# Expert tiles of a routed feed-forward layer: rows loaded by a transposing transfer in place of TensorE transposes

## Chip, core and metric

The kernel runs on one core of one Trainium2 chip. The metric is the device time of one execution in microseconds (us), by its median over runs.

## What is computed

Two layers, each added to its input: a graph product after a layer norm, then a feed-forward layer with one shared expert and eight routed ones, of which each token takes two.

```python
x = x + (adj @ (layernorm(x) @ gw) + gb)        # (64, 128, 128), per graph
xn = layernorm(x)                               # 8192 tokens of 128
shared = gelu(xn @ W1s + b1s) @ W2s + b2s       # 128 -> 512 -> 128
rw = softmax(xn @ Wr); topw, topi = top_k(rw, 2); topw = topw / topw.sum()
mask = sum(one_hot(topi) * topw)                # (token, 8 experts)
priv = gelu(xn @ W1p[e] + b1p[e]) @ W2p[e] + b2p[e]     # for each expert e
x = x + shared + sum_e(mask[e] * priv[e])
```

## The kernel before

Every engine has its own program, written out in order; semaphores join them. There are three stages.

*Stage one (to about 253 us)* goes over 16 groups of four graphs, with the steps of up to six groups interleaved. It computes the graph layer, the shared expert and the router, and packs each token's normalized row as two float16 halves, a high and a low part (128 values each, so 512 bytes), followed by two 4-byte words: the weight of the expert and the number of the row that its result goes to. GpSimd (POOL) scatters each row twice, into the regions of its two experts in the HBM tensor `routed_rows` (line 506). A row there has 130 words.

*Stage two* goes over 71 tiles of 256 routed rows, each of one expert (`tile_steps`, line 421). A step works on four tiles at once, `tx, t0, t1, t2`, each one behind the one before it; with t the tile of `t0`, these are t+1, t, t-1 and t-2, and step t is named by it. Steps are written out for the first eight and the last ones, and loop in between, where the semaphores' values are in registers. In tile numbers:

- SyncE (SP, lines 352 to 386) issues, in order: `load_rows` of a tile (line 357, into one of four buffers `rows`, two rows a partition, 130 KB), then `load_w2` (line 366, a copy of the expert's second weights and bias within SBUF, 320 KB, into one of four buffers `w2_t`), then the same for the next tile. Before each `load_rows` it waits until PE has turned tile t-4 (`t_x_turned`) and POOL has copied its weights and numbers (`t_meta`), and it loads the tile's row number from a table into a register; before each `load_w2` it waits for `t_y_b` of tile t-4.
- PE (TensorE): six up matmuls (line 957), the four transposes of the next tile (`turn_x`, line 943, into a PSUM bank), six up matmuls, then 24 down matmuls of tile t-1 (line 972). The up matmuls read `xT`, which DVE (VectorE) copies out of the bank (line 1378).
- ACT (ScalarE): for each half of the hidden layer a gelu (line 717) and its float16 high part (line 720), and between the two halves `y` of tile t-2, result times weight in two instructions (line 730), which waits for the scatter of tile t-4.
- DVE: the copy into `xT` (1378), the low part of each half (1382), and result plus bias of tile t-1 (1392).
- POOL: waits for `y` of tile t-2, scatters it by two indirect transfers into `routed_parts` (line 527, numbers from `meta`), then copies weights and numbers of tile t out of `rows` into `meta` (line 535).

*Stage three (from about 488 us)* loads the two parts of each token (line 396), adds them and stores the output.

`wait_apart` (line 251) puts each wait into an instruction of its own ahead of the next one, with an increment of a spare semaphore after it where the value is in a register.

Of the kernel before, what the change touches and what calls it, by code (L numbers as in the profile page):

```python
# [28 lines left out]
F16 = mybir.dt.float16  # L29
I32 = mybir.dt.int32  # L30
# [11 lines left out]
TILE = 256  # L42
# [5 lines left out]
ROW = D + 2  # L48
# [47 lines left out]

def build(nc, x, adj, gw, gb, wr, w1s, b1s, w2s, b2s, w1p, b1p, w2p, b2p, out):
    routed = nc.dram_tensor("routed_rows", (SPARE + SPARE_TILES * TILE, ROW), F32, kind="Internal").ap()
    parts = nc.dram_tensor("routed_parts", (RANKS * TOKENS + PADS * TILE, D), F32, kind="Internal").ap()

    with ExitStack() as ctx:
# [70 lines left out]
        tile_row = sb("tile_row", [1, TILES], I32)  # L172

        tile_w, tile_word = sb("tile_w", [1, TILES], I32), sb("tile_word", [1, TILES], I32)
        rows = sb("rows", [128, 4, 2, ROW])
        w2_t = sb("w2_t", [128, 4, 2 * F + 2 * D], F16)
        y_b = sb("y_b", [128, 2, 2, D])
        meta = sb("meta", [128, 4, 2, 2])
# [1 line left out]
        part_t = sb("part_t", [128, SLOTS, RANKS, BLOCK, D])  # L180

        row32 = row[:, :, :, :, :].bitcast(I32)
        rows16 = rows[:, :, :, :].bitcast(F16)
        rows32 = rows[:, :, :, :].bitcast(I32)
        meta32 = meta[:, :, :, :].bitcast(I32)
        pad32 = pad[:, :, :, :].bitcast(I32)

# [12 lines left out]
        def bank_y(slot):  # L200
# [6 lines left out]
        s_adj_in = [sem(f"adj_loaded{n}") for n in range(2)]  # L207
        s_scattered = [sem(f"rows_scattered{n}") for n in range(2)]
        s_spare, s_padded = sem("spare_written"), sem("padding_written")
        s_rows_in = [sem(f"rows_loaded{n}") for n in range(4)]  # L210
        s_w2_in = [sem(f"w2_copied{n}") for n in range(4)]
        s_y_out = [sem(f"y_scattered{n}") for n in range(2)]
        s_part_in = [sem(f"parts_loaded{n}") for n in range(SLOTS)]
# [21 lines left out]

        s_counts, s_table, s_chain = sem("counts_done"), sem("table_ready"), sem("table_steps")
        s_pad_at = sem("padding_rows_ready")
        (t_x_turned, t_xT, t_up, t_gelu, t_hhi, t_hlo, t_down, t_y_b, t_y) = (sem(n) for n in (
            "tile_x_turned", "tile_xT", "tile_up", "tile_gelu", "tile_h_high", "tile_h_low", "tile_down",
            "tile_y_with_bias", "tile_y"))  # L240
        t_meta = sem("tile_meta")
        s_part_sum, s_sum = sem("part_sum"), sem("sum_ready")

        def w16_at(base, layer, part, c):
# [29 lines left out]
        def _(sp):  # L274
# [76 lines left out]

            def load_rows(t, col):

                wait_apart(sp, (t_x_turned, t.number - 3))
                wait_apart(sp, (t_meta, t.number - 3))
                at = sp.value_load(tile_row[0:1, col], min_val=0, max_val=SPARE + (SPARE_TILES - 1) * TILE)  # L356
                sp.dma_start(rows[:, t.slot4, :, :],
                             routed[bass.ds(at, TILE), :].rearrange("(p a) r -> p a r", a=2)).then_inc(
                                 s_rows_in[t.slot4], 16)

            def load_w2(t, col):

# [71 lines left out]
        def _(pool):  # L434
# [87 lines left out]

            def tile_step(tx, t0, t1, t2):
                if t2:
                    wait_apart(pool, (t_y, t2.done))
                    for a in range(2):
                        pool.indirect_dma_start(  # L527
                            parts, bass.IndirectOffsetOnAxis(ap=meta32[:, t2.slot4, a, 1:2], axis=0),
                            y[:, t2.slot, a, :], None).then_inc(s_y_out[t2.slot], 16)
                if t0:  # L530

                    wait(s_rows_in[t0.slot4], (t0.quarter + 1) * 16)
                    wait(s_y_out[t0.slot], (t0.half - 1) * 32)
                    wait_apart(pool, (t_y, t0.number - 3))
                    pool.tensor_copy(meta32[:, t0.slot4, :, :], rows32[:, t0.slot4, :, D:D + 2]).then_inc(t_meta, 1)  # L535

            tile_steps(pool, tile_step)

# [10 lines left out]
        def _(act):  # L549
# [162 lines left out]
            def tile_step(tx, t0, t1, t2):  # L712
                def unit(u):
                    n = t0.number * 2 + u + 1
                    wait(t_up, n)
                    wait(t_hlo, n - 2)
                    act.activation(h[:, u, :], banks[:, 4 + u, :], ACT.Gelu, scale=1.0 / (XS * WS)).then_inc(t_gelu, 1)  # L717
                    wait(t_gelu, n)
                    wait(t_down, t0.number - 1)
                    act.activation(h16[:, t0.slot, 0, u, :], h[:, u, :], ACT.Copy, scale=HS).then_inc(t_hhi, 1)  # L720

                if t0:
                    unit(0)
                if t2:

                    wait(t_y_b, t2.done)
                    wait(s_y_out[t2.slot], t2.half * 32)
                    wait(t_meta, t2.done)
                    for a in range(2):
                        last = act.activation(y[:, t2.slot, a, :], y_b[:, t2.slot, a, :], ACT.Copy,  # L730
                                              scale=meta[:, t2.slot4, a, 0:1])
                    last.then_inc(t_y, 1)
                if t0:
                    unit(1)
# [13 lines left out]
        def _(pe):  # L748
# [186 lines left out]
            pe.wait_ge(s_w2lo, EXPERTS + 1)  # L935
            pe.wait_ge(s_w2hi, EXPERTS + 1)

            def turn_x(t):
                wait(s_rows_in[t.slot4], (t.quarter + 1) * 16)
                wait(t_xT, t.number)  # L940
                for a in range(2):
                    for b in range(2):
                        mm = pe.transpose(bank_x[:, b, a * 128:(a + 1) * 128],  # L943
                                          rows16[:, t.slot4, a, b * D:(b + 1) * D], ident16[:, :])
                mm.then_inc(t_x_turned, 1)

            def tile_step(tx, t0, t1, t2):
                if tx and not t0:
                    turn_x(tx)
                if t0:  # L950
                    at = pe.value_load(tile_w[0:1, bass.ds(t0.number, 1)], min_val=0, max_val=(EXPERTS - 1) * WSPAN)
                    wait(t_xT, t0.done)
                    for u in range(2):
                        wait(t_gelu, t0.number * 2 + u - 1)
                        for v in range(2):
                            for m, (a, b) in enumerate(PARTS):
                                mm = pe.matmul(banks[:, 4 + u, v * TILE:(v + 1) * TILE], w16_at(at, 0, a, 2 * u + v),  # L957
                                               xT[:, t0.slot, b, 0:TILE], start=m == 0, stop=m == 2)
                        mm.then_inc(t_up, 1)
                        if tx and u == 0:  # L960
                            turn_x(tx)
                if t1:
                    bank = bank_y(t1.slot)[:, 0:2 * D]
                    wait(s_w2_in[t1.slot4], (t1.quarter + 1) * 16)
                    wait(t_y_b, t1.number - 1)
                    for p in range(2):
                        for c in range(C):
                            if p == 0 and c % 2 == 0:
                                wait(t_hlo, t1.number * 2 + c // 2 + 1)
                            for m, (a, b) in enumerate(PARTS):  # L970
                                at = c % 2 * TILE + p * 128
                                mm = pe.matmul(bank[:, p * D:(p + 1) * D], h16[:, t1.slot, b, c // 2, at:at + 128],  # L972
                                               w2_t[:, t1.slot4, a * F + c * D:a * F + (c + 1) * D],
                                               start=c == 0 and m == 0, stop=c == C - 1 and m == 2)
                    mm.then_inc(t_down, 1)
# [5 lines left out]
        def _(dve):  # L981
# [390 lines left out]


            def tile_step(tx, t0, t1, t2):
                if tx:
                    wait(t_x_turned, tx.done)
                    wait(t_up, (tx.number - 1) * 2)
                    dve.tensor_copy(xT[:, tx.slot, :, 0:TILE], bank_x[:, :, 0:TILE]).then_inc(t_xT, 1)  # L1378

                def low(u):  # L1380
                    wait(t_hhi, t0.number * 2 + u + 1)
                    dve.scalar_tensor_tensor(out=h16[:, t0.slot, 1, u, :], in0=h[:, u, :], scalar=HS,  # L1382
                                             in1=h16[:, t0.slot, 0, u, :], op0=ALU.mult,
                                             op1=ALU.subtract).then_inc(t_hlo, 1)

                if t0:
                    low(0)
                if t1:

                    wait(t_down, t1.done)  # L1390
                    wait(t_y, t1.number - 1)
                    dve.scalar_tensor_tensor(out=y_b[:, t1.slot, :, :],  # L1392
                                             in0=bank_y(t1.slot)[:, 0:2 * D].rearrange("p (a d) -> p a d", a=2),
                                             scalar=1.0 / (HS * WS),
                                             in1=w2_t32[:, t1.slot4:t1.slot4 + 1, F:F + D].to_broadcast([128, 2, D]),
                                             op0=ALU.mult, op1=ALU.add).then_inc(t_y_b, 1)
                if t0:
                    low(1)
# [32 lines left out]
```

## Time and profile before

| | us |
|---|---|
| median of 3 runs | 527.71 |
| lowest, highest | 527.1, 531.13 |
| profiled execution, span | 528.2 |
| TensorE busy | 417.6 (79%) |
| ScalarE busy | 373.2 (71%) |
| GpSimd busy | 366.2 (69%) |
| VectorE busy | 352.6 (67%) |

The profile page gives the span of its one execution, from the first instruction to the last, and no other time of it. In the trace SPq is SyncE's instruction stream, in which a DMA_DIRECT2D row is the issue of a transfer and not the transfer; PEld is TensorE's weight load. A number in brackets is idle time of the engine before the row and, after the arrow, what ended it. The granted clock is 1.00 at 2.4 GHz and 0.50 at 1.2 GHz.

### The profile page before, as it was taken

Reading aid. Unit: us, or ns where it says so; the run is one execution under the profiler, and the core shown is the slowest. Engines: PE = TensorE matmul, PEld = TensorE weight load, DVE = VectorE, ACT = ScalarE, POOL = GpSimd, SP = SyncE. Lnnn points to the kernel's source line nnn. Section 1 sums busy time; section 2 is a strip of 40 time slices with the busy share of each in tenths; the row PEclk is TensorE's granted clock in tenths of the full one; section 3 lists DMA queues with packets and bytes.
Section 4 is the critical chain, followed back from the end, with each engine's and each line's share of the span. In section 5 each row is a group of like instructions: output and inputs, shape, how many; then the busy total and the mean of one; then the engine's idle time right before and its main releaser. Section 6 shows DMA issues by size and latency. Waiting matters only on the chain.

```text
span 528.2 us, 16425 instructions
## 1 busy us (share of the span) xinstructions
PE 417.6 (79%) x4591; PEld 328.9 (62%) x4592; DVE 352.6 (67%) x1232; ACT 373.2 (71%) x737; POOL 366.2 (69%) x429
## 2 busy tenths in 40 slices
PE   4987998888888887785499999999999999993000
PEld 1543655656665555554388888888888887883000
DVE  2499898777777777776176667777676766672422
ACT  2459777677777777562298999999999998993000
POOL 3157888888888888777167767677777776786565
PEclk9989999888888889788699999999999999998555
DMA  7435142222222241114445555555555555551898
GB/s 204 139 121 150 60 120 80 78 80 82 80 80 80 80 151 40 40 43 150 136 139 184 207 183 184 194 196 194 194 191 193 192 190 176 203 193 41 286 373 294
DMA packets 68537, 79.26 MB, mean 150 GB/s; under 512 B 8493, under 2 KB 49841, under 8 KB 68506
## 3 DMA queue, kind: packets, MB, share of 16 engines
q1 hardware_dynamic: 51418, 56.84, 33.0%
q0 software_dynamic: 8640, 17.84, 9.4%
q10 hardware_dynamic: 8448, 4.20, 2.6%
q8 instruction: 16, 0.26, 0.2%
q14 instruction: 15, 0.12, 0.1%
HBM read 31.56 MB, written 24.02 MB: 105 GB/s over the span
## 4 chain that ended last, share of the span: by engine, by line
POOL 38%; issue 31%; DMA 9%; DVE 8%; PE 5%; SPq 4%; ACT 2%; POOLq 1%; DVEq 1%; ACTq 0%
POOL routed_rows L506 15%; POOL routed_parts L527 13%; DMA part_t<-routed_parts 4%; POOL rstd L489 3%; DMA rows<-routed_rows 3%; POOL rstd L481 2%; POOL meta L535 2%; PE banks L957 2%; DMA routed_rows<-row,slots 2%; DVE xs L1150 2%; SPq L356 1%; PE banks L972 1%; POOL part_t L542 1%; DVE x L1404 1%; DVE h L1266 1%
## 5 line engine op out<-in xcount | busy, mean ns | idle before, releaser
L527 POOL DMA_INDIRECT routed_parts<-y,meta x142 | 139.6, 983 | 68.0 <-issue 53.2
L506 POOL DMA_INDIRECT routed_rows<-row,slots x128 | 137.6, 1075 | 38.2 <-issue 34.4
L1382 DVE SCALAR_TENSOR_TENSOR h<-h 128x512 f16<-128x512 f32 x142 | 99.2, 699 | 48.9 <-ACT h L720 43.8
L957 PE MATMUL banks<-xT,w 128*128 128x256 f16 x852 | 118.0, 276 | 2.4 <-ACT h L717 1.2
L972 PE MATMUL banks<-w_t,h 128*128 128x128 f16 x1704 | 107.1, 219 | 1.4 <-DVE h L1382 1.3
L972 PEld LDWEIGHTS banks<-w_t,h 128*128 128x128 f16 x1704 | 100.9, 98 | 3.6 <-DVE h L1382 1.5
L717 ACT ACTIVATE h<-banks 128x512 f32<-128x512 f32 x142 | 83.0, 585 | 23.2 <-PE banks L957 20.8
L720 ACT ACTIVATE h<-h 128x512 f16<-128x512 f32 x142 | 89.5, 630 | 5.0
L957 PEld LDWEIGHTS banks<-xT,w 128*128 x852 | 74.5, 98 | 17.3 <-issue 5.5
L803 PE MATMUL banks<-w,h 128*128 128x128 f16 x768 | 61.5, 246 | 0.0
L803 PEld LDWEIGHTS banks<-w,h 128*128 128x128 f16 x768 | 54.8, 112 | 8.5 <-DVE h L1266 2.7
L581 ACT ACTIVATE h<-banks 128x512 f32<-128x512 f32 x64 | 37.7, 589 | 28.1 <-DVE h L1266 23.0
L784 PE MATMUL banks<-xT,w 128*128 128x512 f16 x192 | 51.3, 406 | 0.0
L730 ACT ACTIVATE y<-y_b,meta 128x128 f32<-128x128 f32 x142 | 48.2, 387 | 3.1 <-DMA routed_parts<-y,meta 3.1
L1266 DVE SCALAR_TENSOR_TENSOR h<-h 128x512 f16<-128x512 f32 x64 | 43.5, 680 | 2.5 <-ACT h L590 2.5
L1392 DVE SCALAR_TENSOR_TENSOR y_b<-banks,w_t 128x256 f32<-128x256 f32 x71 | 30.1, 424 | 18.8 <-PE banks L972 17.4
L1150 DVE TENSOR_SCALAR xs<-x,mom,rstd 128x128 f32<-128x128 f32 (+1 forms) x64 | 22.7, 464 | 29.1 <-POOL rstd L489 29.0
L590 ACT ACTIVATE h<-h 128x512 f16<-128x512 f32 x64 | 40.1, 627 | 1.5
L943 PE MATMUL banks<-ident,rows 128*128 128x128 f16 x284 | 28.1, 222 | 12.1 <-DMA rows<-routed_rows 11.9
L1378 DVE COPY xT<-banks 128x512 f16<-128x512 f16 x71 | 29.7, 418 | 10.6 <-PE banks L943 10.6
L1404 DVE TENSOR_TENSOR x<-x,part_t 128x512 f32 (+1 forms) x16 | 14.0, 890 | 29.0 <-POOL part_t L542 29.0
L542 POOL TENSOR_TENSOR part_t<-part_t 128x512 f32<-128x512 f32 x16 | 21.9, 1367 | 16.0 <-DMA part_t<-routed_parts 16.0
(121 smaller groups left out, 557.3 us busy)
## 6 DMA issues: line engine op xcount, KB each, us to landing
w_t<-w SPq DMA_DIRECT2D x71, 320.0 KB
rows<-routed_rows SPq DMA_DIRECT2D x71, 130.0 KB
part_t<-routed_parts SPq DMA_DIRECT2D x32, 256.0 KB, 4.8
x_t<-in_x SPq DMA_DIRECT2D x16, 256.0 KB, 3.3
adj_t<-in_adj SPq DMA_DIRECT2D x16, 256.0 KB
out<-x ACTq DMA_DIRECT2D x16, 256.0 KB, 5.6
routed_parts<-y,meta POOLq DMA_INDIRECT x142
w_in<-in_L_ffn_W1p SPq DMA_DIRECT2D x8, 256.0 KB
```

The lines of the kernel that those rows point to most:

```text
L506: pool.indirect_dma_start(routed, bass.IndirectOffsetOnAxis(ap=slots[:, g.slot, r, j:j + 1], axis=0), row[:, g.slot, j, r, :], None).then_ ...
L527: pool.indirect_dma_start(parts, bass.IndirectOffsetOnAxis(ap=meta32[:, t2.slot4, a, 1:2], axis=0), y[:, t2.slot, a, :], None).then_inc(s_ ...
L590: act.activation(h16[:, g.slot, 0, u, :], h[:, u % 2, :], ACT.Copy, scale=HS).then_inc(s_hhi, 1)
L717: act.activation(h[:, u, :], banks[:, 4 + u, :], ACT.Gelu, scale=1.0 / (XS * WS)).then_inc(t_gelu, 1)
L720: act.activation(h16[:, t0.slot, 0, u, :], h[:, u, :], ACT.Copy, scale=HS).then_inc(t_hhi, 1)
L730: last = act.activation(y[:, t2.slot, a, :], y_b[:, t2.slot, a, :], ACT.Copy, scale=meta[:, t2.slot4, a, 0:1])
L784: mm = pe.matmul(banks[:, 4 + u % 2, :], w16_at(SHARED * WSPAN, 0, a, u), xT[:, g.slot, b, :], start=m == 0, stop=m == 2)
L803: mm = pe.matmul(bank_y(0)[:, j * D:(j + 1) * D], h16[:, g.slot, b, u, j * NODES:(j + 1) * NODES], w16_at(SHARED * WSPAN, 1, a, u), start= ...
L957: mm = pe.matmul(banks[:, 4 + u, v * TILE:(v + 1) * TILE], w16_at(at, 0, a, 2 * u + v), xT[:, t0.slot, b, 0:TILE], start=m == 0, stop=m == 2)
L972: mm = pe.matmul(bank[:, p * D:(p + 1) * D], h16[:, t1.slot, b, c // 2, at:at + 128], w2_t[:, t1.slot4, a * F + c * D:a * F + (c + 1) * D] ...
L1266: dve.scalar_tensor_tensor(out=h16[:, g.slot, 1, u, :], in0=h[:, u % 2, :], scalar=HS, in1=h16[:, g.slot, 0, u, :], op0=ALU.mult, op1=ALU. ...
L1382: dve.scalar_tensor_tensor(out=h16[:, t0.slot, 1, u, :], in0=h[:, u, :], scalar=HS, in1=h16[:, t0.slot, 0, u, :], op0=ALU.mult, op1=ALU.su ...
```

## The change

A tile's rows come by a transposing transfer on SP's queue, straight into `tile_xT`, one of four buffers, in the layout that the up matmuls read: partitions are the 128 features, with the high and the low half of the 256 rows beside each other. A second transfer of 8 bytes a row brings weight and number into `meta`. `turn_x` on PE, the copy into `xT` on DVE and the copy into `meta` on POOL go. Each `load_rows` now waits for the up matmuls of tile t-4, and between its two transfers for the scatter of tile t-4 (`s_y_out`), which has read `meta`. The row number is loaded once for both. PE's up matmuls wait for the transfer; POOL's scatter and ACT's `y` wait for the second transfer's semaphore.

The table of row numbers, the up and down matmuls and `load_w2` stay as they are. In stage two partition p of half a now holds row 128a + p of a tile in `meta`, as the up matmuls' columns are the rows in order.

```diff
             def load_rows(t, col):
-                wait_apart(sp, (t_x_turned, t.number - 3))
-                wait_apart(sp, (t_meta, t.number - 3))
+                wait_apart(sp, (t_up, (t.number - 3) * 2))
                 at = sp.value_load(tile_row[0:1, col], min_val=0, max_val=SPARE + (SPARE_TILES - 1) * TILE)
-                sp.dma_start(rows[:, t.slot4, :, :],
-                             routed[bass.ds(at, TILE), :].rearrange("(p a) r -> p a r", a=2)).then_inc(
-                                 s_rows_in[t.slot4], 16)
+                sp.dma_start_transpose(tile_xT[:, t.slot4, :, :],
+                                       routed16[bass.ds(at, TILE), 0:2 * D]).then_inc(s_rows_in[t.slot4], 16)
+                wait_apart(sp, (s_y_out[t.slot], (t.half - 1) * 32))
+                sp.dma_start(meta[:, t.slot4, :, :],
+                             routed[bass.ds(at, TILE), D:D + 2].rearrange("(a p) r -> p a r", p=128)).then_inc(
+                                 s_meta_in[t.slot4], 16)
...
             def tile_step(tx, t0, t1, t2):
                 if t2:
-                    wait_apart(pool, (t_y, t2.done))
+                    wait_apart(pool, (t_y, t2.done), (s_meta_in[t2.slot4], (t2.quarter + 1) * 16))
...
-                if t0:
-
-                    wait(s_rows_in[t0.slot4], (t0.quarter + 1) * 16)
-                    wait(s_y_out[t0.slot], (t0.half - 1) * 32)
-                    wait_apart(pool, (t_y, t0.number - 3))
-                    pool.tensor_copy(meta32[:, t0.slot4, :, :], rows32[:, t0.slot4, :, D:D + 2]).then_inc(t_meta, 1)
...
-                    wait(t_meta, t2.done)
+                    wait(s_meta_in[t2.slot4], (t2.quarter + 1) * 16)
...
-            def turn_x(t):
-                wait(s_rows_in[t.slot4], (t.quarter + 1) * 16)
-                wait(t_xT, t.number)
-                for a in range(2):
-                    for b in range(2):
-                        mm = pe.transpose(bank_x[:, b, a * 128:(a + 1) * 128],
-                                          rows16[:, t.slot4, a, b * D:(b + 1) * D], ident16[:, :])
-                mm.then_inc(t_x_turned, 1)
-
             def tile_step(tx, t0, t1, t2):
-                if tx and not t0:
-                    turn_x(tx)
                 if t0:
...
-                    wait(t_xT, t0.done)
+                    wait(s_rows_in[t0.slot4], (t0.quarter + 1) * 16)
...
-                                               xT[:, t0.slot, b, 0:TILE], start=m == 0, stop=m == 2)
+                                               tile_xT[:, t0.slot4, b, :], start=m == 0, stop=m == 2)
                         mm.then_inc(t_up, 1)
-                        if tx and u == 0:
-                            turn_x(tx)
...
             def tile_step(tx, t0, t1, t2):
-                if tx:
-                    wait(t_x_turned, tx.done)
-                    wait(t_up, (tx.number - 1) * 2)
-                    dve.tensor_copy(xT[:, tx.slot, :, 0:TILE], bank_x[:, :, 0:TILE]).then_inc(t_xT, 1)
-
```

## Rows read from the trace of the kernel before

**Rows 1.** Busy us by stretch (instructions), granted PE clock, DMA share, GB/s
```profile
core 0: us, PE busy (x) PEld busy (x) DVE busy (x) ACT busy (x) POOL busy (x), PEclk, DMA share, GB/s
...
360.00:380.00 20.00, 19.70 (x266) 17.44 (x264) 14.44 (x27) 19.28 (x41) 14.04 (x21) 1.00 0.55 190
```
**Rows 2.** Timeline of ScalarE: start us, us, engine, line, operation [idle before <-releaser]
```profile
272.29 0.60 ACT L717 ACTIVATE h<-banks 128x512 f32<-128x512 f32 x1 [0.21 <-PE banks L957]
...
476.94 0.60 ACT L717 ACTIVATE h<-banks 128x512 f32<-128x512 f32 x1 [0.73 <-PE banks L957]
```
**Rows 3.** Timeline of all engines, 378 to 389 us
```profile
378.18 0.34 SPq L357 DMA_DIRECT2D rows<-routed_rows  x1
...
379.18 0.19 POOL L535 COPY meta<-rows 128x4 int32<-128x4 int32 x1
379.40 0.51 SPq L366 DMA_DIRECT2D w_t<-w  x1
...
380.33 0.39 PE L943 MATMUL banks<-ident,rows 128*128 128x128 f16 x4
...
380.56 0.82 PE L957 MATMUL banks<-xT,w 128*128 128x256 f16 x6
...
380.99 0.35 SPq L357 DMA_DIRECT2D rows<-routed_rows  x1
...
381.26 0.96 POOL L527 DMA_INDIRECT routed_parts<-y,meta  x1 [0.30 <-issue]
...
382.64 0.83 PE L957 MATMUL banks<-xT,w 128*128 128x256 f16 x6
...
383.58 0.60 ACT L717 ACTIVATE h<-banks 128x512 f32<-128x512 f32 x1
...
384.75 0.68 ACT L730 ACTIVATE y<-y_b,meta 128x128 f32<-128x128 f32 x2
...
385.60 0.83 PE L957 MATMUL banks<-xT,w 128*128 128x256 f16 x6
...
386.24 0.98 POOL L527 DMA_INDIRECT routed_parts<-y,meta  x1 [0.45 <-issue]
...
386.54 0.60 ACT L717 ACTIVATE h<-banks 128x512 f32<-128x512 f32 x1
...
387.52 0.96 POOL L527 DMA_INDIRECT routed_parts<-y,meta  x1 [0.30 <-issue]
```
**Rows 4.** Chain of waits, 262 to 300 us, shares by line
```profile
by line: DMA rows<-routed_rows 17.8%; issue 16.4%; POOL routed_parts L527 11.1%; SPq L356 10.5%; PE banks L957 9.7%; PE banks L972 7.5%; SPq L366 5.9%; SPq L364 5.0%; SPq L357 4.9%; ACT y L730 3.6%; POOL meta L535 3.5%; ACT h L717 3.2%; PE 
```
**Rows 5.** Timeline at the start of the expert stage
```profile
257.66 0.59 PE L943 MATMUL banks<-ident,rows 128*128 128x128 f16 x4 [7.76 <-DMA rows<-routed_rows]
...
258.84 1.46 PE L957 MATMUL banks<-xT,w 128*128 128x256 f16 x6 [0.59 <-DVE xT L1378]
...
260.39 0.60 ACT L717 ACTIVATE h<-banks 128x512 f32<-128x512 f32 x1 [14.01 <-PE banks L957]
```
**Rows 6.** The loads of the last stage (L396): ns min/median/max, landing us
```profile
L396 SPq DMA_DIRECT2D part_t<-routed_parts x32: 332/333/982, 487.9 to 518.1; - x32
...
DMA to landing us min/median/max: 2.7/4.8/6.1
```
**Rows 7.** Chain of waits from 485 us; then one row of the timeline
```profile
485.65 2.25 DMA routed_parts<-y,meta
...
487.92 0.35 SPq L396
...
482.84 0.69 ACT L730 ACTIVATE y<-y_b,meta 128x128 f32<-128x128 f32 x2 [2.34 <-DMA routed_parts<-y,meta]
```
**Rows 8.** PE in 4 us stretches: busy us (instructions), granted clock, DMA share, GB/s
```profile
120.00:124.00 4.00, 2.18 (x20) 0.78 0.11 37
124.00:128.00 4.00, 4.00 (x48) 0.79 0.59 176
```

More of the change, by code:

```diff
@@ L98, in build @@
     routed = nc.dram_tensor("routed_rows", (SPARE + SPARE_TILES * TILE, ROW), F32, kind="Internal").ap()
+    routed16 = routed.bitcast(F16)
     parts = nc.dram_tensor("routed_parts", (RANKS * TOKENS + PADS * TILE, D), F32, kind="Internal").ap()
@@ L174, in build @@
         tile_w, tile_word = sb("tile_w", [1, TILES], I32), sb("tile_word", [1, TILES], I32)
-        rows = sb("rows", [128, 4, 2, ROW])
+        tile_xT = sb("tile_xT", [128, 4, 2, TILE], F16)
         w2_t = sb("w2_t", [128, 4, 2 * F + 2 * D], F16)
@@ L182, in build @@
         row32 = row[:, :, :, :, :].bitcast(I32)
-        rows16 = rows[:, :, :, :].bitcast(F16)
-        rows32 = rows[:, :, :, :].bitcast(I32)
         meta32 = meta[:, :, :, :].bitcast(I32)
@@ L209, in build @@
         s_spare, s_padded = sem("spare_written"), sem("padding_written")
-        s_rows_in = [sem(f"rows_loaded{n}") for n in range(4)]
+        s_rows_in = [sem(f"rows_turned{n}") for n in range(4)]
+        s_meta_in = [sem(f"meta_loaded{n}") for n in range(4)]
         s_w2_in = [sem(f"w2_copied{n}") for n in range(4)]
@@ L237, in build @@
         s_pad_at = sem("padding_rows_ready")
[L238 to L241, printed above, removed]
+        (t_up, t_gelu, t_hhi, t_hlo, t_down, t_y_b, t_y) = (sem(n) for n in (
+            "tile_up", "tile_gelu", "tile_h_high", "tile_h_low", "tile_down", "tile_y_with_bias", "tile_y"))
         s_part_sum, s_sum = sem("part_sum"), sem("sum_ready")
```

## The prediction

> **What bounds the kernel now.** I read first the busy time by stretches [rows 1]. The expert stage runs from about 257 to 488 us. In the 20 us from 360 on TensorE is busy 98%, ScalarE 96%, GpSimd 70% and the DMA engines 55%; after it only the summing of the parts is left. So the change can act on a stage of about 230 us, and there the time of one tile decides, 71 times over. The first gelus of tiles 4 and 70 start at 272.29 and 476.94 [rows 2]: 204.65 us for 66 tiles, 3.10 us each.
>
> Then I read one tile in order of time [rows 3]. ScalarE's own round runs from the gelu at 383.58 over a high half, the y (two), a second gelu and high half to the next tile's gelu at 386.54: 2.96 us, and no row of it shows idle time before it. TensorE's round is the same 2.96 us (L957 at 382.64 and again at 385.60). Both are full, and the 0.14 us by which the mean tile is longer is stalls. What these are is in the chain of waits of the stage's first part [rows 4]: the load of the rows and SyncE's steps hold the largest shares. The ring behind it runs over four tiles: POOL's copy of the weights and ids (L535) for tile t-4 frees the buffer, SP issues the load for t some 1.6 us later (end of L535 at 379.37, load at 380.99), it lands in some 2.2 us, PE turns it, and so on to POOL again. So rows now arrive barely in time, with ring, ScalarE and TensorE all near 3 us.
>
> In rows 3 the tile numbers are these: the load at 378.18 is that of tile 40, its turning on PE 380.33, its up matmuls 382.64, its gelu 383.58; the y at 384.75 and the two scatters at 386.24 and 387.52 are those of tile 38, as step t handles y and scatter of t-2.
>
> **What goes.** Four PE transposes a tile, 380.33 to the next matmuls at 380.56, so 0.23 us of PE's round; the DVE copy of 0.42 us; POOL's copy of 0.19 us or more. With ScalarE full at 2.96 us these are worth at most 3.10 - 2.96 = 0.14 us a tile. At the start of the stage the first tile no longer goes through transposes and copy before its up matmuls: 257.66 to 258.84 [rows 5], 1.2 us.
>
> **What comes, on SP.** SP runs its queue in order. Now a tile costs it: gap before the row load some 1.0 us (380.99 - 379.91 is 1.08, with one more wait than it will have), issue 0.35, gap 0.88, issue of the w2 copy 0.51 [rows 3]: 2.7 to 2.8 us. The added small load costs another issue; the nearest rows are plain issues of 0.33 to 0.98 [rows 6], and I take 0.35, with 0.3 for its address and wait. That alone makes 3.4 us a tile of SP work, over the 3.10 of now.
>
> But the decisive part is the wait that stands ahead of the small load: the scatter of tile t-4 must have landed. Queued behind it on SP are the w2 copy of t and the row load of t+1. Before, that condition (s_y_out) stood on POOL, where only a copy was behind it. When is it met? Scatter t-4 is started in step t-2. For t = 40, the second scatter of tile 36 started at 381.26 and took 0.96 [rows 3], so it ended at 382.22. The very last scatter started at 485.65 and landed 2.25 later [rows 7], so 1.29 after its end. So tile 40's small load could go out at 383.5 at the earliest (382.22 + 1.29), whereas now tile 41's rows are already issued at 380.99. They would go out at 383.51 + 3.1 = 386.6, 5.6 us later, at a time when the gelu of tile 41 has to start (386.54).
>
> This makes a new ring, from the landing of scatter t-4 to the landing of scatter t-1, so over three tiles, not four:
> - landing to issue of the small load: from 0.02 (a constant wait: landed at 487.90, next issue 487.92 [rows 7]) to about 1.6 (the 379.37 to 380.99 above, with its register load); I take 0.40, as only an address is worked out, nearer to the first.
> - small load 0.35, gap 0.88, w2 issue 0.51, gap 1.00: 2.74.
> - issue of the row load to the start of the up matmuls: a plain load takes 2.15 (378.18 to 380.33). The trace shows no transposing transfer. It could be no dearer, as it moves 128 instead of 130 KB; I see nothing that would make it shorter. At the dear end, the loads of the last stage take 2.7 to 6.1 us to land [rows 6], so +4.0. I take +0.6, the cheap end of these rows (2.7): 2.75.
> - up matmuls to gelu 0.94 (382.64 to 383.58). After a wait of the first tile, at the low clock, the same took 1.55 (258.84 to 260.39 [rows 5]). The ring leaves PE idle some 3 us once in three tiles, since the other two periods are SP's 3.4. In an earlier stage a 4 us stretch with 1.8 us idle had a clock of 0.78, and the next 0.79 [rows 8]; so I add 0.4 of the 0.61: 1.34.
> - gelu to y 1.17; y to first scatter 1.49; first scatter to end of the second 2.24 (386.24 to 388.48); landing 1.29: 6.19.
>
> Sum 0.40 + 2.74 + 2.75 + 1.34 + 6.19 = 13.42 us for three tiles, 4.47 a tile. It is above ScalarE's 2.96 and SP's 3.4, so it decides. Cheapest ends: 0.02 for 0.40, no addition for transposing, full clock, gives 12.0, 4.0 a tile; dearest transfer: 16.8, 5.6 a tile.
>
> Over 66 tiles: 66 x (4.47 - 3.10) = +90.4. Off that come 1.2 at the start and 1.2 of the 2.3 us that the last y waits now [rows 7], as the last tiles' scatters will be further apart. Total +88. The profiled execution gives no time of its own beside its span of 528.2 us; the runs' median of 527.71 stands 0.5 below it. The span would become 616.2, and a run 615.7: I say 616.
>
> **Two rules of the Trainium skill.** The row load now lands 2.15 us after its issue [rows 3]. The page "Advanced Engine Details and Errata", section X-Bar Transpose (TRN2), says that on this chip transposing transfers are as fast as ordinary ones. By that rule the addition of 0.6 falls away, and the ring is 12.8, 4.27 a tile, 603 us as an estimate. No run so far shows one. Against the change speaks the page "VectorE: DVE Perf Modes", section The three transpose paths: it puts a 128x128 block at 390 ns on TensorE and 1309 ns by transfer. Four blocks one behind another would make 5.2 us a tile by that page's figure, an estimate that is the third rival's case.
>
> **The rivals.**
> 1. SP's sequencer only. If the scatter's landing is always early enough, 3.4 us a tile is the bound: 66 x 0.3 - 1.2 gives +19, 547 us. For it: SP's rows. Against: the times of one tile above, where the landing comes 2.5 us after the present issue of the next rows.
> 2. Faster: the ring through POOL's copy and the turning is gone, and ScalarE's 2.96 decides: 66 x 0.14 + 1.2 gives -10, 517 us. It needs the landing of scatter t-4 before SP is through with row load t, so with SP ahead, and SP's work per tile under 2.96 us, so the small load for less than 0.25 us with all that belongs to it. The cheapest issue row is 0.33. It decides from where tile 41's rows are issued by 382.85 in the terms of rows 3 (its up matmuls stand at 385.60, less 2.75).
> 3. The transposing transfer itself is slow, in issue or in landing: at +4.0 the ring is 5.6 a tile, 66 x 2.5 - 2.4 gives +163, 690 us. From +2 on (4.94 a tile, 647 us) I count it as this case. For it: nothing in the trace speaks for a price so high, nor excludes it; the DMA engines are half free in the stage [rows 1].
> 4. That rows are not turned as meant, or the edit does nothing: the loads and copies that it removes are single named instructions, so this can only be a shift of a per cent: 525 to 531.
>
> **How the numbers follow.** Forecast 0.75; SP only 0.08; faster 0.04; slow transfer 0.11; nothing 0.02. The forecast's own range is 590 (12.2 us ring) to 645 (14.8). The range for 8 in 10 takes in part of the slow transfer and some of the ground toward SP only: 582 to 660. About 1% either way is what can be told from no change here. Faster by over 1%: 0.04, within 1%: 0.03, slower by over 1%: 0.93.
>
> **What would show it.** In the changed kernel's trace a tile takes some 4.5 us from gelu to gelu, unevenly: two periods near 3.4 and one near 6 in each three. TensorE's wait ahead of the up matmuls ends on the rows' transfer, and SP's own waits name the scatter's landing, some 2 us in every third tile or more. ScalarE's share falls from 95% to about 65% in the stage, and the granted clock shows dips below 1. DVE and POOL have less work and wait more. The prediction is wrong if SP does not wait for the scatter, if the row loads are issued more than a tile ahead of use, if the period is near 3.0 or 3.4, or if the landing of a transposing load takes over 5 us, where the size fails and not the sign.

## The result and the profile after

The changed kernel takes 640.46 us (median of 4, 637.65 to 642.2), the one before 528.37 us (median of 4, 527.1 to 531.13): a ratio of 1.207, 95% interval 1.199 to 1.214. The forecast was 616 us in a range of 582 to 660, so sign and order are right and the rise of 112 us is 24 more than forecast. Where a ratio is given, runs over 1.5% above the fastest of their kernel (slow ones) are left out of it; times are medians of all runs.

From the page of the changed kernel: the span, and the costliest groups of the expert stage with their idle time.

```profile
span 640.3 us, 15535 instructions
...
L527 POOL DMA_INDIRECT routed_parts<-y,meta x142 | 140.3, 988 | 204.0 <-ACT y L724 177.6
L940 PE MATMUL banks<-tile_xT,w 128*128 128x256 f16 x852 | 124.3, 304 | 112.7 <-DMA tile_xT<-routed_rows 112.3
...
L711 ACT ACTIVATE h<-banks 128x512 f32<-128x512 f32 x142 | 83.1, 585 | 131.3 <-PE banks L940 129.7
```

The up matmuls (L940, the former L957) waited 112 us for the rows' transfer, and the gelus 130 us for the matmuls; POOL's scatters waited 178 us for y. The stretch that answers to [rows 1] shows ScalarE at 65% and the clock at 0.91, as foretold:

```profile
core 0: us, PE busy (x) PEld busy (x) DVE busy (x) ACT busy (x) POOL busy (x), PEclk, DMA share, GB/s
...
400.00:420.00 20.00, 14.47 (x169) 12.65 (x167) 6.95 (x12) 12.91 (x27) 8.65 (x9) 0.91 0.44 128
```

The first gelus of tiles 4 and 70 start at 274.28 and 588.74:

```profile
274.28 0.60 ACT L711 ACTIVATE h<-banks 128x512 f32<-128x512 f32 x1 [1.34 <-PE banks L940]
...
588.74 0.60 ACT L711 ACTIVATE h<-banks 128x512 f32<-128x512 f32 x1 [0.89 <-PE banks L940]
```

That is 4.76 us a tile against 3.10 [rows 2], and 66 x 1.66 = 110 us is all but 2 of the rise. One turn of the ring follows, with rows of several engines as in [rows 3], from the second scatter of one tile to that of the tile three later.

```profile
399.82 0.97 POOL L527 DMA_INDIRECT routed_parts<-y,meta  x1 [0.30 <-issue]
...
402.59 0.40 SPq L357 DMA_DIRECT2D meta<-routed_rows  x1
...
403.85 0.53 SPq L366 DMA_DIRECT2D w_t<-w  x1
...
406.05 1.23 SPq L354 DMA_TRANSPOSE tile_xT<-routed_rows  x1
...
409.03 2.58 PE L940 MATMUL banks<-tile_xT,w 128*128 128x256 f16 x12 [2.37 <-DMA tile_xT<-routed_rows]
410.44 1.22 SPq L354 DMA_TRANSPOSE tile_xT<-routed_rows  x1
410.45 0.60 ACT L711 ACTIVATE h<-banks 128x512 f32<-128x512 f32 x1 [2.61 <-PE banks L940]
...
411.61 0.68 ACT L724 ACTIVATE y<-y_b,meta 128x128 f32<-128x128 f32 x2
...
413.13 0.97 POOL L527 DMA_INDIRECT routed_parts<-y,meta  x1 [3.30 <-ACT y L724]
...
414.40 1.09 POOL L527 DMA_INDIRECT routed_parts<-y,meta  x1 [0.30 <-issue]
```

In order: the scatter at 399.82 lands 2.52 us after its start (next fence), the small load (L357) goes out at 402.59, the w2 copy (L366) at 403.85, the next transposing load at 406.05; its rows are there for the up matmuls at 409.03, gelu 410.45, y 411.61, scatters 413.13 and 414.40. That is 14.58 us for three tiles, where the mean is 14.3 (three times 4.76). But the rows of SP show something else too: from the transposing load at 406.05 to the next at 410.44 are 4.39 us, and in them SP waited for nothing. The two transfers of the turn, from the chain of waits:

```profile
399.82 2.52 DMA routed_parts<-y,meta
...
406.05 2.76 DMA tile_xT<-routed_rows
```

And the instruction by itself (ns min/median/max), with SP's own waits in the stage (us in total, times, longest us):

```profile
L354 SPq DMA_TRANSPOSE tile_xT<-routed_rows x71: 1211/1229/1750, 256.9 to 585.0; - x71
...
DMA to landing us min/median/max: 2.6/2.8/4.1
```

```profile
SPq L256 <- DMA routed_parts<-y,meta: 15.8, 22, 1.6
```

The issue of one transposing load takes SP 1.23 us, where the plain one took 0.34. SP's waits for the scatter are 22 in 66 tiles, one in each turn of the ring, with 15.8 us in all or 0.7 each: the ring is there, but SP is busy nearly all of the time between.

### The profile page after: what moved, and what is told of

The parts are those of the page before. It is cut to its first block, busy times and chain, and to the rows that moved or that the text cites. A ratio compares the mean times of both kernels' runs of the same rounds, so it can differ in the third digit from the quotient of the medians.

```text
span 640.3 us, 15535 instructions
## 1 busy us (share of the span) xinstructions
PE 421.8 (66%) x4307; PEld 327.0 (51%) x4308; DVE 323.8 (51%) x1161; ACT 375.1 (59%) x737; POOL 347.7 (54%) x358
## 4 chain that ended last, share of the span: by engine, by line
issue 28%; POOL 21%; DMA 19%; SPq 13%; DVE 7%; PE 7%; ACT 4%; POOLq 0%; DVEq 0%; ACTq 0%
POOL routed_rows L506 12%; DMA tile_xT<-routed_rows 8%; DMA routed_parts<-y,meta 7%; PE banks L940 4%; POOL routed_parts L527 3%; SPq L353 3%; POOL rstd L489 2%; SPq L366 2%; DMA part_t<-routed_parts 2%; SPq L354 2%; SPq L364 2%; SPq L357 2%; POOL rstd L481 2%; ACT y L724 2%; ACT h L711 2%
## 5 line engine op out<-in xcount | busy, mean ns | idle before, releaser
L940 PE MATMUL banks<-tile_xT,w 128*128 128x256 f16 x852 | 124.3, 304 | 112.7 <-DMA tile_xT<-routed_rows 112.3
L506 POOL DMA_INDIRECT routed_rows<-row,slots x128 | 140.7, 1100 | 38.5 <-issue 36.2
L940 PEld LDWEIGHTS banks<-tile_xT,w 128*128 x852 | 84.1, 107 | 141.7 <-issue 124.4
L953 PE MATMUL banks<-w_t,h 128*128 128x128 f16 x1704 | 115.7, 228 | 2.7 <-DMA w_t<-w 2.4
L953 PEld LDWEIGHTS banks<-w_t,h 128*128 128x128 f16 x1704 | 110.3, 103 | 6.4 <-DMA w_t<-w 2.6
L797 PE MATMUL banks<-w,h 128*128 128x128 f16 x768 | 58.6, 239 | 0.0
L797 PEld LDWEIGHTS banks<-w,h 128*128 128x128 f16 x768 | 52.2, 109 | 8.2 <-DVE h L1247 3.0
L778 PE MATMUL banks<-xT,w 128*128 128x512 f16 x192 | 48.6, 389 | 0.0
L536 POOL TENSOR_TENSOR part_t<-part_t 128x512 f32<-128x512 f32 x16 | 21.5, 1348 | 15.8 <-DMA part_t<-routed_parts 15.6
L849 PE MATMUL banks<-ident,x 128*128 128x128 f16 x128 | 10.6, 230 | 29.1 <-issue 29.1
L593 ACT ACTIVATE x<-xs 128x512 f16<-128x512 f32 x16 | 10.1, 630 | 32.0 <-DVE xs L1131 32.0
```

What stands on the lines that cost most here:

```text
L506: pool.indirect_dma_start(routed, bass.IndirectOffsetOnAxis(ap=slots[:, g.slot, r, j:j + 1], axis=0), row[:, g.slot, j, r, :], None).then_ ...
L778: mm = pe.matmul(banks[:, 4 + u % 2, :], w16_at(SHARED * WSPAN, 0, a, u), xT[:, g.slot, b, :], start=m == 0, stop=m == 2)
L797: mm = pe.matmul(bank_y(0)[:, j * D:(j + 1) * D], h16[:, g.slot, b, u, j * NODES:(j + 1) * NODES], w16_at(SHARED * WSPAN, 1, a, u), start= ...
```

## The experiments

W is the theory that SP's own work sets the time; R, that the ring through the scatter's landing does. Period is from the gelu of tile 4 to that of tile 70, in the profiled execution; time is the median. The kernel before ran beside each set, with medians of 528.4 to 531.8; ratios are to those runs.

| kernel | wait for scatter | issues of SP a tile | period, us | time, us |
|---|---|---|---|---|
| before | none on SP | plain, w2 | 3.10 | 528.4 |
| changed | t-4 | transposing, small, w2 | 4.76 | 640.5 |
| eight buffers | t-8 | transposing, small, w2 | 4.38 | 614.8 |
| plain load | t-4 | plain, small, w2 | 4.73 | 637.0 |
| plain load, eight buffers | t-8 | plain, small, w2 | 3.76 | 571.0 |
| no small load, wait kept | t-4 | transposing, w2 | 4.44 | 621.7 |
| no small load, no wait | none | transposing, w2 | 3.77 | 575.8 |
| eight buffers, w2 by ACT | t-8 | transposing, small | 3.42 | 551.9 |

**Eight buffers for weights and numbers.** The wait is for the scatter of tile t-8. SP's loop is written out for eight tiles here, not four.

```diff
-        meta = sb("meta", [128, 4, 2, 2])
+        meta = sb("meta", [128, 8, 2, 2])
...
-                wait_apart(sp, (s_y_out[t.slot], (t.half - 1) * 32))
-                sp.dma_start(meta[:, t.slot4, :, :],
+                wait_apart(sp, (s_y_out[t.slot], (t.half - 3) * 32))
+                sp.dma_start(meta[:, t.slot8, :, :],
```

> The changed kernel with eight buffers for weights and numbers in place of four, so that SP's wait ahead of the small load is for the scatter of tile t-8, long landed; SP issues the same instructions as before. The changed kernel's period is 4.77 us a tile (gelu of tile 4 to tile 70). Theory W (SP's own work is the bound: issues 1.23 + 0.41 + 0.53 and gaps of at least 0.3 + 0.87 + 0.95 make 4.3 us): the period falls only to 4.3 to 4.4, time 610 to 616 us. Theory R (the ring through the scatter's landing is the bound, and with it gone SP is not far above ScalarE): period 3.4 to 3.6, time 550 to 565 us.

Measured 614.77 us, ratio to before 1.159 (1.151 to 1.166); period 4.38. This is near W (4.3 to 4.4 and 610 to 616 us): with no wait for a scatter left, the time fell by 26 us only. SP's rows now come in its own step, 4.39 us here, with no wait between them:

```profile
320.41 1.23 SPq L355 DMA_TRANSPOSE tile_xT<-routed_rows  x1
322.02 0.40 SPq L358 DMA_DIRECT2D meta<-routed_rows  x1
323.30 0.53 SPq L367 DMA_DIRECT2D w_t<-w  x1
324.80 1.24 SPq L355 DMA_TRANSPOSE tile_xT<-routed_rows  x1
```

Not all of the 26 us is the wait. In the changed kernel the gap ahead of the row load is 1.67 us at the end of a loop round (404.38 to 406.05) and 0.99 in the next step. With eight tiles a round there are nine such ends fewer, some 6 us by an estimate from these gaps. That leaves some 20 us for the wait; by the mean gap ahead of the small load, 0.59 us in the changed kernel and 0.31 here, it is 18. The kernels below with eight buffers have the longer loop too.

**A plain transfer in place of the transposing one.**

```diff
-                sp.dma_start_transpose(tile_xT[:, t.slot4, :, :],
-                                       routed16[bass.ds(at, TILE), 0:2 * D]).then_inc(s_rows_in[t.slot4], 16)
+                sp.dma_start(tile_xT[:, t.slot4, :, :],
+                             routed16[bass.ds(at, TILE), 0:2 * D].rearrange("(p a) r -> p a r", a=2)).then_inc(
+                                 s_rows_in[t.slot4], 16)
```

> The changed kernel with a plain transfer of the same 128 KB in place of the transposing one; the rows are not transposed, so the experts' results are others. Everything else stays, the wait for the scatter of tile t-4 too. Theory W: SP's work falls by 1.23 - 0.35 = 0.88 to 3.4 to 3.5 us a tile, time 553 to 560 us. Theory R: the ring of 13.8 us over three tiles falls by what issue and landing get shorter, some 0.8, to 13.0, 4.3 a tile: time 606 to 612 us.

Measured 637.04 us (median of 4, 628.82 to 639.88): 3.4 us less than the changed kernel, or 8 without the two longest of its four runs, though SP's issue fell to 0.60 us. W fails here by 77 us, and R was too low by 25. This load's issue and landing, and SP's waits between 320 and 520 us:

```profile
L354 SPq DMA_DIRECT2D tile_xT<-routed_rows x71: 554/597/634, 255.8 to 577.6; - x71
...
DMA to landing us min/median/max: 2.4/2.6/3.4
```

```profile
SPq L256 <- DMA routed_parts<-y,meta: 29.1, 26, 2.3
```

In these 200 us SP waits 29 us for scatters, and in the whole stage 52 us, against 15.8 in the changed kernel. What it saves in issuing it spends waiting. From the start of the issue to the landing are 2.6 us here and 2.8 there, so the ring gets shorter by 0.2 us and not by the 0.8 that I expected, and it had been 14.3 us in the mean and not the 13.8 that I began from.

**Both at once.** The two edits above together.

> Both bounds lowered at once: eight buffers for weights and numbers (the wait is for the scatter of tile t-8), and a plain transfer of the same bytes in place of the transposing one (rows not transposed, so the experts' results are others). Each alone left 4.38 and 4.73 us a tile. Theory 'two bounds of one height' : only SP's work is left, 0.60 + 0.40 + 0.52 of issues and gaps of 0.30 + 0.86 + 1.00, 3.7 us a tile: time 568 to 575 us. If something third (landing of the loads, the low clock) held 4.4 to 4.7 in both, it stays above 610 us.

Measured 571.01 us, ratio 1.075 (1.070 to 1.081), as expected. Each edit alone gives 26 and 3 us (or 8), the two together 69. So there are two bounds of nearly one height, and whoever lowers one sees the other.

**Without the small load, with and without its wait.**

```diff
                 wait_apart(sp, (s_y_out[t.slot], (t.half - 1) * 32))
-                sp.dma_start(meta[:, t.slot4, :, :],
-                             routed[bass.ds(at, TILE), D:D + 2].rearrange("(a p) r -> p a r", p=128)).then_inc(
-                                 s_meta_in[t.slot4], 16)
+                if isinstance(t.number, int) and t.number < 4:
+                    sp.dma_start(meta[:, t.slot4, :, :],
+                                 routed[bass.ds(at, TILE), D:D + 2].rearrange("(a p) r -> p a r", p=128)).then_inc(
+                                     s_meta_in[t.slot4], 16)
```

The second kernel also drops the first line. In both, ACT and POOL wait for the first four small loads only, later tiles use these four's weights and numbers, and the last stage adds rows of the input, of the same size, in place of the parts. Wait kept:

> As the kernel without small load (same parts left out), but SP still waits for the scatter of tile t-4 at that place. Theory W: the wait costs little, period 3.6 to 3.8, time 562 to 578 us. Theory R: the ring of 13.8 us loses the small load's 0.4 and its address, 13.2 over three tiles, 4.4 a tile: time 610 to 618 us. If both this run and the one with eight buffers fall only a little below the changed kernel, work and ring are two bounds of nearly one height.

Measured 621.69 us, period 4.44: 4 us over R's band and 44 over W's. Wait dropped too:

> The changed kernel without the small load and without its wait from tile 4 on (later tiles use the weights and numbers of the first four; the last stage adds rows of the input in place of the routed parts, same sizes). The transposing load stays. Theory W: SP's work is 4.3 less 0.41 and its gap 0.3, 3.6 us a tile: time 562 to 568 us. Theory R: with the wait gone the period is that of ScalarE, 3.0 to 3.1: time 522 to 530 us.

Measured 575.83 us, period 3.77, 8 us over W's band and 46 over R's. Between these two kernels only the wait differs, and it costs 46 us, as SP's work is now low enough for it to show; between the changed kernel and the one with eight buffers the same wait costs some 20.

**The wait alone, in the kernel before.** No transposing load, no small load; PE's transposes and both copies stay.

```diff
                 sp.dma_start(rows[:, t.slot4, :, :],
                              routed[bass.ds(at, TILE), :].rearrange("(p a) r -> p a r", a=2)).then_inc(
                                  s_rows_in[t.slot4], 16)
+                wait_apart(sp, (s_y_out[t.slot], (t.half - 1) * 32))
```

> The kernel before with one thing added: SP waits, between the row load of tile t and its w2 copy, for the scatter of tile t-4 to have landed. Nothing else is changed; PE transposes, both copies and SP's work (2.8 us a tile) stay. Theory R (the wait closes a ring over three tiles by itself): landing to w2 issue 1.0, w2 issue and gap 1.5, load to turning 2.15, turning to gelu 3.25, gelu to y, scatters and landing 6.2 to 6.5, in all 14.1 to 14.4, 4.7 to 4.8 a tile: time 630 to 642 us. Theory W (SP's work makes the time, the wait is met whenever SP is not behind): 527 to 535 us.

Measured 683.85 us (median of 4, 680.89 to 691.36), ratio 1.296 (1.284 to 1.309), 42 us over R's band. One wait on an otherwise untouched kernel costs 155 us, more than the whole change. Its periods come in threes, 3.0, 3.0 and 10.3 us. The chain of waits of one turn, and then stretches of it (PE busy us and matmuls, granted clock, DMA share, GB/s):

```profile
398.71 2.24 DMA routed_parts<-y,meta
...
401.84 0.51 SPq L367
...
403.43 2.17 DMA rows<-routed_rows
405.64 0.61 PE banks L944 x4
406.25 1.28 PE banks L958 x6
407.53 2.56 PE banks L973 x24
410.09 1.07 PE banks L958 x6
411.27 0.61 ACT h L718
...
412.43 0.69 ACT y L731 x2
...
415.21 2.22 DMA routed_parts<-y,meta
```

```profile
402.00:405.00 3.00, 0.00 (x0) 0.83 0.52 175
405.00:408.00 3.00, 2.36 (x17) 0.50 0.41 159
408.00:411.00 3.00, 3.00 (x27) 0.54 0.45 154
```

Scatter 398.71, w2 copy 401.84, load 403.43, turning 405.64, then TensorE: six up matmuls 1.28, 24 down matmuls 2.56, six up matmuls 1.07 before the gelu at 411.27, and the scatter at 415.21. So 16.5 us for this turn. From turning to gelu are 5.63 us, where [rows 3] has 3.25 (380.33 to 383.58): PE stood still for 5 us, and then the granted clock was 0.50, the low level, between 405 and 408 us. These 2.4 us more are what my 14.1 to 14.4 left out. With a shorter wait it was the same in the turn shown of the changed kernel: the 12 up matmuls at 409.03, after 2.37 us of waiting, took 2.58 us, and the clock was 0.54 from 409 to 412 us.

**The same wait, further back.** For the scatter of tile t-5 and of t-6; tiles 4 to 7 are written out ahead of the loop. Against the kernel above the first line goes; each of the two kernels has one of the others.

```diff
-                wait_apart(sp, (s_y_out[t.slot], (t.half - 1) * 32))
+                wait_apart(sp, (s_y_out[(t.slot + 1) % 2], (t.half - 1 - (t.slot == 0)) * 32))     # t-5
+                wait_apart(sp, (s_y_out[t.slot], (t.half - 2) * 32))                               # t-6
```

> The kernel before with SP's added wait at the same place, but for the scatter of tile t-5 in place of t-4. Ring theory: with t-4 the ring took 16.3 us over three tiles, of which 2.4 by TensorE's low clock; now it spans four tiles: 13.9 to 16.3 over four, 3.5 to 4.1 a tile, time 554 to 594 us. If the wait has a price by itself and not by the ring's length, the time stays near the 684 us of t-4.

> The same with the scatter of tile t-6. Ring theory: 13.9 us over five tiles is 2.8 a tile, below the kernel's own 3.10, so the wait costs nothing: 527 to 533 us. If a wait of this kind on SP costs by itself, 540 us or more.

Measured 578.03 us for t-5 (ratio 1.085, 1.080 to 1.091; period 3.78) and 529.97 us for t-6 (ratio 0.998, 0.994 to 1.001), both within the ring's bands. The price goes by the number of tiles that the ring spans: three 5.43 us a tile, four 3.78, five nothing. The wait instruction itself costs nothing that can be measured; its price is the ring.

**The transposing load in two halves.** PE's up matmuls wait for both.

```diff
-                sp.dma_start_transpose(tile_xT[:, t.slot4, :, :],
-                                       routed16[bass.ds(at, TILE), 0:2 * D]).then_inc(s_rows_in[t.slot4], 16)
+                for a in range(2):
+                    sp.dma_start_transpose(tile_xT[:, t.slot4, :, a * 128:(a + 1) * 128],
+                                           routed16[bass.ds(at + a * 128, 128), 0:2 * D]).then_inc(s_rows_in[t.slot4], 16)
```

> The changed kernel with each transposing load split into two, of 128 rows each; same bytes, same results. If an issue has a fixed price (1.23 us each), SP's work rises to some 5.6 us a tile: time 690 to 705 us. If the price goes by the blocks transposed, each costs some 0.6 to 0.7 and the pair 1.3 to 1.4: time 641 to 655 us.

Measured 722.26 us, ratio 1.364 (1.354 to 1.374), 17 us over the band of a fixed price. The price is one of the instruction:

```profile
L355 SPq DMA_TRANSPOSE tile_xT<-routed_rows x142: 1174/1200/2002, 261.7 to 672.1; - x142
```

```profile
400.55 2.53 SPq L355 DMA_TRANSPOSE tile_xT<-routed_rows  x2
...
406.40 2.55 SPq L355 DMA_TRANSPOSE tile_xT<-routed_rows  x2
```

Half the rows cost 1.20 us to issue against 1.23 for all. SP's step is 5.85 us (400.55 to 406.40), and the measured period, first gelu 286.47 to 675.87 over 66 tiles, 5.90. SP never waited for a scatter between 260 and 680 us: here its work alone is the bound.

**w2 copies on ScalarE's queue**, with eight buffers. SP issues only the two loads of the rows.

```diff
                     last.then_inc(t_y, 1)
+                    if not (isinstance(t2.number, int) and t2.number + 4 >= TILES):
+                        n = t2.number + 4
+                        at = act.value_load(tile_word[0:1, bass.ds(n, 1)], min_val=0,
+                                            max_val=(EXPERTS - 1) * WSPAN // 2)
+                        act.dma_start(w2_words[:, t2.slot4, :],
+                                      w_words[:, bass.ds(at + F, F + D)]).then_inc(s_w2_in[t2.slot4], 16)
```

> The changed kernel with eight buffers for weights and numbers, and the w2 copies from tile 4 on issued by ScalarE after y in place of SP. SP's work falls to 1.23 + 0.41 + 0.35 + 0.95, some 2.95 us a tile. Theory W: the bound passes to ScalarE, whose round of 2.96 us gets register load and issue, 0.9 to 1.0 if they stand in line with its work: 3.9, time 578 to 588 us; if they hide behind running instructions, 3.1 to 3.4, time 530 to 550 us. If neither SP's work nor the wait explains the changed kernel and the transposing transfer's own landing does, the time stays near the 615 us of the kernel with eight buffers.

Measured 551.86 us, ratio 1.043 (1.035 to 1.050): the best kernel with a transposing load, 2 us over the nearer band, and still slower than the one before. With SP relieved the kernel runs at 3.42 us a tile with the same transposing load, so its landing is not what held the others. ACTq is ScalarE's instruction stream.

```profile
401.76 1.22 SPq L355 DMA_TRANSPOSE tile_xT<-routed_rows  x1
401.81 0.52 ACTq L732 DMA_DIRECT2D w_t<-w  x1
...
402.50 0.60 ACT L712 ACTIVATE h<-banks 128x512 f32<-128x512 f32 x1 [0.33 <-DVE h L1365]
```

```profile
341.14 1.25 SPq L355 DMA_TRANSPOSE tile_xT<-routed_rows  x1
...
344.00 1.29 SPq L355 DMA_TRANSPOSE tile_xT<-routed_rows  x1
```

```profile
SPq L257 <- PE banks L947: 13.2, 28, 0.7
```

ScalarE's issue at 401.81 lies over running work, but the gelu after it starts late (402.50, 0.33 us idle) and behind DVE. SP's own step is no longer the bound: where it does not wait it is 2.9 us (341.14 to 344.00), and between 320 and 460 us SP waits 13 us for the up matmuls. So the 3.42 come from elsewhere, by the rows above from ScalarE's round with its new register load and issue, which no run tests by itself.

**POOL's copy ahead of its scatters, in the kernel before.** In `tile_step` of POOL the two `if` blocks change places, nothing else.

> The kernel before with one order changed on POOL: in each step the copy of weights and numbers of tile t comes ahead of the scatters of tile t-2, so the row buffer is given back about a scatter pair (2.2 us) earlier. If the ring of four tiles through copy, load, turning and scatter is what keeps the kernel before above ScalarE's round of 2.96 us, the period falls from 3.10 to 2.97 to 3.02: time 519 to 523 us. If not, it stays within 1%: 525 to 531 us.

Measured 538.88 us, ratio 1.018 (1.010 to 1.025): slower by 1 to 2.5%, so neither 519 to 523 nor 525 to 531. The chains of waits of both kernels between 300 and 440 us, shares by line, the kernel before first:

```profile
by line: issue 49.0%; POOL routed_parts L527 38.4%; POOL meta L535 6.0%; DMA rows<-routed_rows 2.2%; POOLq L258 1.2%; POOLq L256 1.0%; PE banks L957 1.0%; PE banks L972 1.0%; POOLq L426 0.6%; POOLq L93 0.5%; ACT h L717 0.4%; ACT y L730 0.3%
```

```profile
by line: DMA routed_parts<-y,meta 26.4%; issue 22.0%; PE banks L957 16.4%; PE banks L972 11.4%; ACT h L717 6.7%; POOL routed_parts L533 6.6%; ACT y L730 4.4%; PE banks L943 1.8%; POOL meta L529 1.5%; ACTq L93 0.8%; POOLq L256 0.6%; POOLq L2
```

In the kernel before the chain runs along POOL: its two scatters 38%, its copy 6% and the gaps between its instructions most of the 49% issue. The rows' load has 2%. POOL's waits and its copies over these 140 us, the kernel before first (a copy's mean in ns after the comma):

```profile
POOL routed_parts L527 <- issue: 39.3, 91, 0.7
...
POOL routed_parts L527 <- ACT y L730: 1.2, 1, 1.2
...
L535 POOL COPY meta<-rows 128x4 int32<-128x4 int32 x45 | 11.4, 254 | 0.2
```

```profile
POOL routed_parts L533 <- issue: 38.5, 82, 0.6
...
POOL routed_parts L533 <- ACT y L730: 2.3, 2, 1.2
...
L529 POOL COPY meta<-rows 128x4 int32<-128x4 int32 x43 | 16.2, 376 | 0.2
```

So in its steady part POOL waits for almost nothing, and its own round is as full as ScalarE's: scatters 0.98 and 0.96, copy 0.25, gaps 0.87 (39.3 us over 45 tiles), 3.07 us, where a tile takes 3.08 between 300 and 440 us. The ring of four tiles through the row buffer is not what holds it there. In the other order the copy takes 0.38 and the gaps 0.90, which makes 3.21, and with the waits 3.3, against 3.28 measured in that stretch. So POOL's round adds up to both periods, which is a sum from rows and not a test: the chain of the second kernel, with 26% in the scatter's landing, goes another way, and why its copy takes longer is open. No further run was made on it.

## Why the prediction was right, and where its sizes were off

**What bounds the kernel before.** ScalarE and TensorE near 2.96 us was right, but POOL was left out: its round of 3.07 us, gaps included, stands above both. That the 0.14 us above the 2.96 are stalls of the ring through POOL's copy was read from the stage's first 38 us [rows 4], where the loads of the rows did hold the chain. From 300 us on they don't, and the run with the changed order speaks against it. The forecast used the measured 3.10 and not its cause.

**What goes.** Worth at most 0.14 us a tile: no run contradicts it, and no run with the copies gone came below 528 us. The 1.2 us at the start did not come. The first gelu is at 261.36 us, against 260.39 [rows 5]; from the first load's issue, at 256.9, to it are 4.5 us against 5.1, so 0.6 was gained, and the load went out later. Nor did the 1.2 at the end: from the gelu of tile 70 to the last scatter are 9.47 us against 8.71.

**The ring of three tiles.** It exists, and it was the right place to look: the wait alone costs 155 us in the kernel before, its price vanishes when it reaches back six tiles, and with a plain load, whose own SP work would allow 3.76 us a tile, it holds 4.73. Its terms, forecast and measured in the turn shown (399.82 to 414.40):

| term | forecast | measured |
|---|---|---|
| landing to small load | 0.40 | 0.25 |
| small load, gap, w2 copy | 1.74 | 1.79 |
| gap to the row load | 1.00 | 1.67 (mean of the stage 1.16) |
| row load to up matmuls | 2.75 | 2.98 |
| up matmuls to gelu | 1.34 | 1.42 |
| gelu to first scatter | 2.66 | 2.68 |
| first scatter to second's end, landing | 3.53 | 3.79 |
| three tiles | 13.42 | 14.58 |

The gap is longer since a register load before it took 0.60 us and the end of a loop round falls into it. The landing took 1.55 us after the end of the second scatter, not the 1.29 of the very last scatter.

**The work of SP.** This is the step that failed. I put a transposing load at 0.35 us of issue and placed all its extra price in the landing; so "that alone makes 3.4 us a tile of SP work" should have been 4.3 to 4.4. The kernel with eight buffers measured it: 4.38 us a tile, 614.8 us. The first rival, SP's sequencer only, was priced at 547 us and would have deserved 615. By its own work SP then leaves the ring little to wait for (22 waits of 0.7 us in the mean, where some 2 were foretold), and SP's steps are not the foretold 3.4, 3.4 and some 6 but mostly 4.4, with 5.1 to 5.7 at a wait or at the end of a loop round. Measured alone, work gives 4.38 and the ring with a plain load 4.73; both together 4.76. Part of the success is luck: SP's work alone, a bound that the prediction put at 547 us, makes some 615, so the time would have come out at the forecast 616 with no ring at all. The experiments show the ring, and the time alone does not.

**The price of transposing.** The transposing load lands 2.8 us after the start of its issue, a plain one of the same bytes 2.6; the issue takes 1.23 against 0.60 us and was the dearer part here. On the Trainium skill's page "Advanced Engine Details and Errata", section X-Bar Transpose (TRN2), a transposing transfer is as fast as an ordinary one, and with 2.8 against 2.6 the trace agrees to 0.2 us. On the Trainium skill's page "VectorE: DVE Perf Modes", section The three transpose paths, a 128x128 block takes 1309 ns by transfer, and this does not add up by blocks here: a load of four such blocks landed after 2.8 us, issue and all. The rival built on a slow transfer needed 2 to 4 us more in the ring; from the row load to the up matmuls are 2.98 us against 2.15 [rows 3], 0.8 more, and the 3.42 us period with w2 on ScalarE's queue excludes a slower landing as the bound.

**Faster.** It needed SP's work under 2.96 us a tile. In the changed kernel it is 4.4; it came to 2.9 only with the w2 copies taken away from SP, and then the period was still 3.42.

## What to carry to other kernels

A queue that issues in order turns each wait into a wait of everything behind it: before adding one, write down what is queued behind it, close the ring back to the event waited for, and divide its length by the number of tiles that it spans. The same wait, reaching two tiles further back, was free here. And an issue is work: add up the sequencer's step with the issue time of the very instruction, for a transfer can be cheap in the DMA engines and dear on the queue that issues it; if two bounds lie close, an experiment must lower both to show either.

## What the hardware showed unexpectedly

A transposing issue takes SP 1.20 to 1.23 us, for 128 rows as for 256. A plain load of 256 rows of 512 bytes with gaps between them takes 0.60 us to issue, one of the same rows whole, 130 KB without gaps, 0.34. A register load from SBUF on SP takes 0.28 us in the median, and up to 0.83 in the changed kernel, and the end of a loop round adds some 0.7 us to SP's step. After 5 us of waiting TensorE worked at a granted clock of 0.50, and the way from turning to gelu took 5.63 us instead of 3.25, so here a wait of PE lengthened the very ring that caused it.
